# First attention: who normalises the widest score tile

### Which function is being tuned?

```python
q_full = jnp.concatenate([q_nope, q_pe], axis=-1)
k_full = jnp.concatenate([k_nope, jnp.broadcast_to(k_pe, (b, H, s, DR))], axis=-1)
scores = jnp.einsum('bhqd,bhkd->bhqk', q_full, k_full) * scale
causal = jnp.triu(jnp.ones((s, s), dtype=bool), k=1)
scores = jnp.where(causal, -jnp.inf, scores)
attn = jax.nn.softmax(scores.astype(jnp.float32), axis=-1).astype(q_full.dtype)
out = jnp.einsum('bhqk,bhkd->bhqd', attn, v)
out = out.transpose(0, 2, 1, 3).reshape(b, s, H * DV)
return out @ w_o.T
```

### Which lines change?

For the first attention alone (`first_by_act=True`; the second attention keeps the old way), the 128x512 tile of part 0 is no longer multiplied by DVE. DVE still makes the reciprocal. ACT multiplies, with a Copy activation whose scale is the reciprocal, in place in SBUF. In ACT's order this comes after the exponentials of parts 0 and 1 of head `n + 1` and ahead of `act_oT` of head `n`. PE's first transposes wait for the new semaphore `normed_act` and for DVE's multiplication of part 1.

```diff
+    def act_norm_first(self, act, n):
+        act.wait_ge(self.inverted, n * 3 + 1)
+        (i,) = self.PARTS[0]
+        act.activation(self.row(i), self.row(i), ACT.Copy, scale=self.inv[:, i:i + 1]).then_inc(self.normed_act, 1)
+
     def dve_norm(self, dve, n, part):
         dve.wait_ge(self.exp, n * 3 + part + 1)
         for i in self.PARTS[part]:
             last = dve.reciprocal(self.inv[:, i:i + 1], self.sum[:, i:i + 1])
         last.then_inc(self.inverted, 1)
+        if part == 0 and self.first_by_act:
+            return
         dve.wait_ge(self.inverted, n * 3 + part + 1)
         for i in self.PARTS[part]:
             last = dve.tensor_scalar(self.row(i), self.row(i), self.inv[:, i:i + 1], None, ALU.mult)
         last.then_inc(self.normed, 1)
...
     def pe_turn(self, pe, n, part):
-        if part < 2:
+        if self.first_by_act:
+            if part == 0:
+                pe.wait_ge(self.normed_act, n + 1)
+            if part < 2:
+                pe.wait_ge(self.normed, n * 2 + 1 + part)
+        elif part < 2:
             pe.wait_ge(self.normed, n * 3 + 2 + part)
...
                 for part in range(3):
                     core.act_exp(act, 0, part)
+                core.act_norm_first(act, 0)
                 take_qT(1)
...
                     if left > 1:
                         core.act_exp(act, n + 1, 0)
                         core.act_exp(act, n + 1, 1)
+                        core.act_norm_first(act, n + 1)
                     core.act_oT(act, n)
```

More of the change, by code:

```diff
@@ L929, with __init__ @@
 class Core:
-    def __init__(self, nc, ctx, name, c, rows, values, kT, qT, turn_bank):
+    def __init__(self, nc, ctx, name, c, rows, values, kT, qT, turn_bank, first_by_act=False):
         sb = lambda n, s, d=F32: ctx.enter_context(nc.sbuf_tensor(f"{name}_{n}", s, d))
@@ L952, in __init__ @@
         self.normed, self.turned, self.pT_act, self.pT_dve = sem("normed"), sem("p_turned"), sem("pT_act"), sem("pT_dve")
-        self.oT_again = sem("oT_again")
+        self.oT_again, self.normed_act, self.first_by_act = sem("oT_again"), sem("normed_act"), first_by_act
         self.summed, self.oT_act, self.oT_dve, self.y_done = sem("o_summed"), sem("oT_act"), sem("oT_dve"), sem("y_done")
@@ L1202, in mla @@
                     lambda u, j: [(latent[:, j, 0, :], 0), (latent[:, j, 1, :], 1)], kT, qT,
-                    [c.bank[2], c.bank[4], c.bank[3]])
+                    [c.bank[2], c.bank[4], c.bank[3]], first_by_act=True)
         assert unused <= weights.end, (unused, weights.end)
```

### What did one profiled run look like?

How to read it: one execution, slowest core, us unless ns; L and a number is a source line. 1 busy time by engine, 2 the same in 40 slices (tenths; PEclk the granted TensorE clock), 3 DMA queues, 4 the chain that set the end, 5 groups by cost and what they waited for, 6 DMA issues and landing times. The chain is left out here.

```text
span 2361.8 us, 38130 instructions
## 1 busy us (share of the span) xinstructions
PE 2125.6 (90%) x13024; PEld 1883.2 (80%) x13024; DVE 1721.5 (73%) x3573; ACT 1275.7 (54%) x2873; POOL 728.9 (31%) x715
## 2 busy tenths in 40 slices
PE   7999879999999979999889679989998999996896
PEld 6888778888898967888668568778877887885686
DVE  6555558788887876555488578878887887886785
ACT  5333267667676765333344346666665666664442
POOL 3100032222232313000045354434443443442344
PEclk9999889999998998999899789999999999998898
DMA  4000220000000001000200211111211121112001
GB/s 184 1 1 0 58 77 12 1 11 0 11 0 0 1 30 71 1 0 1 89 1 0 72 34 38 46 41 44 51 37 38 46 51 40 46 46 72 1 1 36
DMA packets 35270, 76.02 MB, mean 32 GB/s; under 512 B 10402, under 2 KB 14500, under 8 KB 31908
## 3 DMA queue, kind: packets, MB, share of 16 engines
q1 hardware_dynamic: 35140, 74.33, 10.8%
HBM read 34.99 MB, written 2.10 MB: 16 GB/s over the span
## 5 line engine op out<-in xcount | busy, mean ns | idle before, releaser
L1925 POOL TENSOR_TENSOR mha_swapped<-mha_swapped,mha_sin 128x512 f32<-128x512 f32 x128 | 167.3, 1315 | 315.9 <-DMA mha_swapped<-mha_raw 315.3
L463 ACT ACTIVATE moe_silu<-bank 128x512 f32<-128x512 f32 x112 | 67.1, 599 | 319.1 <-PE bank L63 319.0
L545 DVE TENSOR_TENSOR moe_h<-moe_silu,bank 128x512 f32<-128x512 f32 x112 | 77.0, 687 | 201.8 <-ACT moe_silu L463 194.0
L1929 POOL TENSOR_TENSOR mha_raw<-mha_raw,mha_swapped 128x512 f32<-128x512 f32 x128 | 174.7, 1366 | 142.1 <-DVE mha_raw L1956 142.1
L988 ACT ACTIVATE mha_core_p<-bank,mha_core_neg_max 128x512 f32<-128x512 f32 (+3 forms) x256 | 133.4, 525 | 118.3 <-DVE mha_core_neg_max L979 118.3
L61 PE MATMUL bank<-moe_xT_hi,moe_w_hi 128*128 128x512 f32 x448 | 180.1, 402 | 2.8 <-DVE moe_xT_lo L245 2.8
L62 PE MATMUL bank<-moe_xT_lo,moe_w_hi 128*128 128x512 f32 x448 | 179.1, 400 | 0.0
L63 PE MATMUL bank<-moe_xT_hi,moe_lo 128*128 128x512 f32 x448 | 177.7, 397 | 0.0
L1452 POOL TENSOR_TENSOR mla_q_sin<-mla_q,mla_sin 128x128 f32<-128x128 f32 x128 | 56.2, 460 | 357.3 <-ACT mla_q L1362 357.2
L988 ACT ACTIVATE mla_core_p<-bank,mla_core_neg_max 128x512 f32<-128x512 f32 (+3 forms) x256 | 134.4, 528 | 51.5 <-DVE mla_core_neg_max L979 51.5
L999 DVE TENSOR_SCALAR mha_core_p<-mha_core_p,mha_core_inv 128x512 f32<-128x512 f32 (+3 forms) x256 | 157.0, 634 | 6.8
(11 more groups left out here) (301 smaller groups left out, 7585.3 us busy)
## 6 DMA issues: line engine op xcount, KB each, us to landing
mha_swapped<-mha_raw SPq DMA_DIRECT2D x256, 128.0 KB, 2.3
mha_nat_nat<-in_L_attn_pairs SPq DMA_DIRECT2D x8, 1024.0 KB, 8.3
moe_nat<-in_L_ffn_tiles SPq DMA_DIRECT2D x4, 1536.0 KB, 12.8
moe_nat<-in_L_ffn_tiles SPq DMA_DIRECT2D x4, 1152.0 KB, 9.7
mla_batch<-mla_down SPq DMA_DIRECT2D x4, 640.0 KB, 3.2
x<-in_L_attn_hidden_states SPq DMA_DIRECT2D x4, 512.0 KB, 7.6
mla_nat_o<-in_L_attn_o SPq DMA_DIRECT2D x1, 2048.0 KB, 11.4
ffn_nat_g<-in_L_ffn_w_gate SPq DMA_DIRECT2D x2, 1024.0 KB, 7.9
```

Of the source, the lines that this page charges most:

```text
L545: dve.tensor_tensor(h[n % 2][:], silu[n % 2][:], u_bank[n % 2][:], ALU.mult).then_inc(s_h, 1)
L1925: pool.tensor_tensor(swapped[:, i, :], swapped[:, i, :], sin[:], ALU.mult).then_inc(s_sin, 1)
L1929: pool.tensor_tensor(raw[:, i, :], raw[:, i, :], swapped[:, i, :], ALU.add).then_inc(s_rot, 1)
```

### What were the times without the change?

| | |
|---|---|
| median of 3 runs | 2362.38 us (2359.17 to 2363.94) |
| profiled execution | 2363.52 us, its span 2361.8 us |
| busy over the span | PE 2125.6 us (90%), DVE 1721.5 (73%), ACT 1275.7 (54%), POOL 728.9 (31%) |
| mean granted TensorE clock | 0.952 of full |
| heads of the first attention | about 352 to 872 us of the span |

### What did the forecast say?

TensorE was taken to pace the first attention's heads, busy 496.5 of 520 us. ACT's later output half costs 0.34 us in about 49 heads, 17 us, over 2362: 2379 us predicted, range 2365 to 2390.

### What happened to the run time?

The edit cost 0.74% of the run time.

The changed kernel takes 2378.99 us (median of 4 runs, 2376.35 to 2379.69) against 2362.44 us (2359.17 to 2363.94): 16.6 us more by the medians (a factor of 1.0070); the ratio estimated with its 95% interval is 1.0074 (1.0059 to 1.0089), small but clear of the noise. The profiled execution took 2379.06 us, its span 2377.2 us, 15.4 us above the span of before.

A forecast was written before the change was run, and what follows sets the result against it.

The forecast's parts named there:

- DVE's relief: First attention's heads: DVE's third maximum cannot start before TensorE's last score matmul, so dropping the multiplication gains next to nothing.
- The strongest objection: DVE's chain paces the third maximum: DVE 0.4 us earlier per head, 15.4 us gap closes, about 2350 us; faster 0.1.
- The gap before the projection: TensorE's idle ahead of the projection's weight load, about 0.31 us in 49 heads, ended by the later output half, DVE's.
- held 0.52 us by the copy: ACT's extra instruction ahead of both its steps towards the projection, sized by one of the same width.
- The slack was said to be 0.18 us: Before the projection: DVE's output half done at 557.39 us, ACT's at 557.21, so ACT's was the earlier.
- 0.34 us per head forecast: ACT's output half lands at about 557.73 us, 0.34 us behind DVE's old end, delaying the projection.
- 49 heads: Heads where the projection's weight load waits: 0.34 us in each of about 49, 17 us in all.
- the extra heads and the clock: Heads at batch ends may add a little; a higher granted clock after longer gaps may take a little back; neither sized.

### Why was the prediction right, and which of its terms were off?

**The main cause.** The change costs 16.6 us because ACT's new 128x512 scaled copy stands ahead of ACT's half of each head's output, for which TensorE's projection waits. The copy holds ACT 0.61 us, of which 0.28 us was slack and 0.33 us reaches TensorE: the head period went from 7.66 to 7.98 us. In the profile of the changed kernel the projection's matmul waits for ACT's half by name in 55 heads, 24.2 us; before, in none. Four runs show it from different sides. With ACT's copy alone, DVE's multiplication kept, the kernel took 2383.4 us, the whole loss. With DVE's relief alone it took 2363.9 us, ratio to before 1.0004 (0.9991 to 1.0016). With a quarter of the tile on ACT, 0.29 us, it took 2364.1 us, ratio 1.0006 (0.9992 to 1.0020): up to the slack, ACT's added work is free. With a second copy ahead of the first it took 2422.6 us, 43.6 us more: behind the slack, it costs in full.

**DVE's relief was said to be worth next to nothing: right.** The freed multiplication stood ahead of the head's third maximum, which started 0.04 us behind TensorE's last score matmul. With it gone DVE waits for that matmul, 44.5 us over the heads in place of 7.7, and the maximum starts no earlier. The strongest objection, that DVE's chain paced this maximum and about 2350 us would result, is refuted by the run with the relief alone.

**The gap before the projection was read as a wait for the later half of the output: right.** The profile names no engine for it; it says "issue". With DVE's multiplications of two parts left out, DVE's half came early, the gap row vanished, and the kernel took 2341.8 us. ACT's half kept its place in that run, 0.13 us behind the start of the transposes. So the gap was real slack for ACT, which had to be used up before its delay could cost anything. The word "issue" comes from the form of the wait: in the 48 heads of the loop the semaphores are waited for by a semaphore instruction and a register instruction ahead of the weight load, not by the load itself.

**ACT was said to be held 0.52 us by the copy: too small; it is 0.61.** The 0.52 us came from a neighbouring copy of the same width without a scale column. The Trainium skill, "ScalarE: Activation LUTs", section "What ACT_TABLE_LOAD costs", gives 186 ns + 0.833 ns for each element of a row, about 93 ns more for each operand that points to a column, and an overlap of about 93 ns between instructions back to back. By that page, as an estimate, this copy would last 706 ns and hold ACT 613 ns, and the copy of 128 columns 386 ns and 293 ns. The traces agree: 716 ns and 0.61 us for the first, 0.40 us and 0.29 us for the second.

**The slack was said to be 0.18 us: too small; it is 0.28.** The 0.18 us is the distance between the ends of the two halves. The hand-over to TensorE differs as well: the projection began 0.25 us after DVE's half and begins 0.15 us after ACT's, so ACT gains another 0.10 us. That the two misses cancel is luck: 0.34 us per head forecast, 0.33 us (0.61 - 0.28) found.

**The cost was counted for 49 heads, which gave 17 us: right for the heads of the loop, and the rest came out near nothing.** The 48 heads inside the loop account for 31.0 - 15.4 = 15.6 us of longer gap. Measured directly, at full clock in both kernels, their steps take 385.1 us in place of 370.1, 15.0 us more. The 16 unrolled heads at the batch ends pay too: their wait for ACT grew from 8.4 to 13.1 us. But the steps at the batch ends are 1.4 us shorter in all (142.7 us for 144.1), since TensorE is busy 4.1 us less there, at a granted clock of 0.92, 0.92, 1.00 and 1.00 for the four batches in place of 0.84, 0.96, 0.84 and 1.00. One and the same step, from the first unrolled head to the second, took 10.5 to 10.7 us where the clock was 1.00 and 13.1 to 13.2 us where it was 0.74 (before and in the change, first three batches). The forecast had named the extra heads and the clock and sized neither; that they nearly cancel is luck as well.

**The place of the copy.** Placed behind the first half of the output instead, it cost the same, 2380.6 us. DVE's half was then on time, so what costs is the delay of ACT's own half.

**Why the two hand-overs differ.** In the kernel before, the wait for DVE's half was an instruction of its own in TensorE's queue, and 0.11 us passed from its start to the next one. The wait for ACT's half was carried by that next one, a register instruction, and 0.11 us passed from there to the weight load. So the projection starts 0.25 us behind DVE's half and 0.15 us behind ACT's. In the unrolled heads, which have no register instruction there, it is 0.15 and 0.05. That the order of the two waits decides which engine pays the longer way follows from these times; no run exchanged them.

**Still open** is why the clock at the batch ends was what it was, and whether DVE's relief gives back a few microseconds of the loss: ACT's copy alone took 4.4 us more than the change, with intervals that overlap.

### What carries over to other kernels?

Work taken from a busy engine gains only if that engine's next instruction was waiting for it, and not for somebody else: look whether it starts right behind its other input. Work given to a less busy engine is free only up to the slack at the point where the paced engine meets it (here 0.28 us, with ACT busy just 54% of the span), and then costs in full. Read that slack from the input's end to the consumer's start (0.43 us for ACT here) and take off the hand-over that this input has when it comes last (0.15 us). Look at the queue's own instructions ahead of the consumer: a gap that a profile calls "issue" can be a wait for another engine. And size a moved instruction by one of the same form, scale column included.

### What was not expected of the hardware?

The same TensorE work gave different busy times, and not in one direction. In the steps of the loop heads the granted clock was 1.00 before, with ACT's copy, and with the copy doubled, though TensorE's gap ahead of the projection grew from 0.31 to 0.65 and 1.13 us. It fell at the first head and around the batch ends, where a step from head to head lasts up to 14 us and TensorE waits over 1 us at a time. There it was 0.84, 0.96, 0.84 and 1.00 for the four batches before, 0.92, 0.92, 1.00 and 1.00 in the change, and 0.85, 0.89, 0.85 and 0.87 with the copy doubled. So longer gaps went with a higher clock once and with a lower one the next time, and a forecast can't count on either. What decides between the clock's two levels here (1.2 and 2.4 GHz) these runs do not show. To price a change, compare stretches in which both kernels had the same granted clock: over the 48 steps of the loop heads the first copy cost 15.0 us and the second 27.4, near the 0.33 and 0.61 us per head that the timelines give, where the whole kernels differed by 16.6 and 43.6 us.
